# Window attention on one core: another order of the exponential, the copies and the text steps in ScalarE's list

**Trace summary.** The page is one execution under the profiler, slowest core; times in us unless marked ns, Lnnn a source line. Parts: engine busy times, 40 slices in busy tenths (PEclk is TensorE's granted clock), DMA queues, the critical chain, the costliest instruction groups (busy, mean ns, idle before and its releaser), DMA issues. The chain is left out here.

```text
span 1927.2 us, 44659 instructions
## 1 busy us (share of the span) xinstructions
PE 1571.4 (82%) x15704; PEld 625.1 (32%) x15704; DVE 1369.3 (71%) x1941; ACT 1346.1 (70%) x2676; POOL 1274.2 (66%) x1400
## 2 busy tenths in 40 slices
PE   7799997969999789767777777777766697799999
PEld 2355553326555423212222222222211122233332
DVE  5788895168888632889999999999999615612111
ACT  7688887668888675867766776766665477555555
POOL 5666574065676431699999999999998614444443
PEclk9799999989999998867767667776676699899999
DMA  2011100001010000566655556665555000122232
GB/s 80 13 23 21 21 16 2 1 5 26 19 21 19 7 1 1 120 142 140 134 122 120 122 129 133 136 133 126 120 120 119 23 1 0 35 61 67 67 70 46
DMA packets 94061, 123.30 MB, mean 64 GB/s; under 512 B 51040, under 2 KB 70816, under 8 KB 93600
## 3 DMA queue, kind: packets, MB, share of 16 engines
q1 hardware_dynamic: 93856, 120.58, 28.0%
HBM read 97.30 MB, written 17.23 MB: 59 GB/s over the span
## 5 line engine op out<-in xcount | busy, mean ns | idle before, releaser
L1507 POOL TENSOR_TENSOR mb_hc<-mb_hst,mb_crep 128x396 f32<-128x396 f32 x512 | 515.6, 1025 | 40.2 <-DVE mb_hst L1463 35.5
L1463 DVE TENSOR_TENSOR_SCAN mb_hst<-mb_da,mb_carry,mb_dr 128x396 f32<-128x396 f32 x448 | 514.4, 1149 | 0.0
L1327 ACT ACTIVATE mb_da<-mb_rep,a_t 128x396 f32<-128x396 f32 x512 | 304.8, 619 | 154.3 <-DVE mb_hst L1463 147.0
L1449 DVE TENSOR_TENSOR mb_dr<-mb_rep,mb_brep 128x396 f32<-128x396 f32 x512 | 336.5, 657 | 5.5 <-issue 5.5
L1277 PE MATMUL mb_ysum<-mb_hc,pack_mamba 128*32 128x396 f32 x1024 | 160.4, 710 | 108.9 <-POOL mb_hc L1507 108.3
L508 POOL TENSOR_TENSOR at_km<-at_kf,pack_base 128x784 f32<-128x784 f32 x128 | 195.7, 1534 | 69.7 <-ACT at_kf L744 69.7
L1710 ACT ACTIVATE me_hid<-me_ps,pack_moe 128x396 f32<-128x396 f32 x256 | 137.0, 587 | 122.1 <-PE me_ps L1644 122.1
L1698 POOL TENSOR_TENSOR me_xm<-y,me_spread 128x396 f32<-128x396 f32 x128 | 119.8, 937 | 137.5 <-PE me_ps L1644 122.5
L1265 PE MATMUL mb_brep<-mb_bc,pack_mamba 32*128 32x396 f32 x256 | 157.5, 704 | 31.3 <-DVE mb_dr L1449 30.6
L240 POOL TENSOR_TENSOR cn_sq<-cn_xs 128x396 f32<-128x396 f32 x82 | 69.4, 849 | 162.8 <-DVE cn_xs L212 162.2
L772 ACT ACTIVATE at_pt<-at_tp 98x512 f32<-98x512 f32 x256 | 137.6, 589 | 16.5 <-PE at_tp L620 15.9
(11 more groups left out here) (216 smaller groups left out, 3206.6 us busy)
## 6 DMA issues: line engine op xcount, KB each, us to landing
mb_rep<-dt_rows SPq DMA_DIRECT2D x128, 396.0 KB, 6.8
mb_crep<-c_rows SPq DMA_DIRECT2D x128, 198.0 KB, 8.6
dt_rows<-mb_dtu SPq DMA_DIRECT2D x32, 396.0 KB, 2.4
me_spread<-pick_rows SPq DMA_DIRECT2D x30, 396.0 KB, 5.2
at_xw<-at_xw SPq DMA_DIRECT2D x60, 98.0 KB, 2.6
out_dram<-me_tok SPq DMA_DIRECT2D x32, 99.0 KB
tx_w<-txt_w_dram SPq DMA_DIRECT2D x12, 129.0 KB, 2.4
pack_swin<-swin_dram SPq DMA_DIRECT2D x2, 649.5 KB, 5.6
```

The costliest lines, as they stand in the source:

```text
L1327: act.activation(da[:, g % DAB, :], rep[:, k % 2, w % 4, 0, :], ACT.Exp, scale=p["A"][:, w:w + 1]).then_inc(decay, 1)
L1449: dve.tensor_tensor(dr[g % DRB][:, :CH], rep[:, k % 2, w % 4, 1, :], brep[g4 % 2][:, :CH], ALU.mult).then_inc(driven, 1)
L1463: dve.tensor_tensor_scan(hst[:, g % HSB, :], da[:, g % DAB, :], dr[g % DRB][:, :CH], before, ALU.mult, ALU.add).then_inc(scanned, 1)
L1507: pool.tensor_tensor(hc[:, g % HCB, :], hst[:, g % HSB, :], crep[:, k % 2, w // 4, :], ALU.mult).then_inc(hc_done, 1)
```

**Old kernel.**

| what | value |
|---|---|
| time, median of 3 runs | 1927.45 us (1926.4 to 1927.45) |
| profiled execution, its own time | 1928.96 us |
| its span | 1927.2 us |
| busy over the span: PE, DVE, ACT, POOL | 82%, 71%, 70%, 66% |
| busy from 150 to 250 us, inside the first attention: PE, DVE, ACT, POOL | 90.81, 88.47, 88.28, 68.05 us |
| granted TensorE clock from 150 to 250 us | 1.00 |
| exponential of a quarter (L766, in that stretch) | 28, mean 861 ns |
| probability copy (L772, in that stretch) | 56, mean 589 ns |
| key copy (L744), query copy (L749), projection copy (L786) | 591, 598, 577 ns |
| four value copies of a chunk (L759) | 475 ns each |

**Reference program.**

```python
def _swin_block(x, p, shift, rpi, amask):
    ...
    qkv = (xw @ p['qkv_w'].T + p['qkv_b']).reshape(B_, N, 3, NH, HD).transpose(2, 0, 3, 1, 4)
    q, k, v = (qkv[0], qkv[1], qkv[2])
    attn = jnp.einsum('bhnd,bhmd->bhnm', q * SCALE, k)
    attn = attn + p['rpb'][rpi].transpose(2, 0, 1)[None]
    ...
    attn = jax.nn.softmax(attn, axis=-1)
    o = jnp.einsum('bhnm,bhmd->bhnd', attn, v).transpose(0, 2, 1, 3).reshape(B_, N, C)
    o = o @ p['proj_w'].T + p['proj_b']
    ...

for i in range(L):                       # text, L = 12
    h = layernorm(x, ln_g[i], ln_b[i])   # its rstd is the "text power"
    x = x + min_gru(h, W[i])
```

**Modification.** Only the order inside ScalarE's slot, and in its finish, is another. In every slot the exponential stands ahead of the two probability copies. The projection copy stands behind them, the text steps ahead of the value copies, and the key copy stands behind the exponential and the probability copies, directly ahead of the query copies. In slot 3 the reciprocals stand ahead of the text logarithm. No operation, size or buffer differs.

```diff
+                    if q % 2 == 1 and not is_first(c):
+                        reciprocals(c - 1, q // 2)
                     if q == 3:
                         text_from_bank(k, 4 * j + 3)
-                    if q == 0 and not within_first_two(c):
-                        proj_copy(j, c - 2)
-                    if q % 2 == 1 and not is_first(c):
-                        reciprocals(c - 1, q // 2)
+                    if not (is_first(c) and q == 0):
+                        exponential(*quarter_before(c, q))
                     if behind:
                         pt_copy(cb, qb, 0)
                         pt_copy(cb, qb, 1)
+                    if q == 0 and not within_first_two(c):
+                        proj_copy(j, c - 2)
+                    text_steps(k, 4 * j + q)
+                    if q == 0:
+                        vt_copy(j, c)
+                        text_affine(k, 4 * j)
                     if q == 1 and ahead:
                         k_copy(1 - j, c + 1)
-                    if not (is_first(c) and q == 0):
-                        exponential(*quarter_before(c, q))
-                    if q == 1 and ahead:
                         q_copies(1 - j, c + 1)
-                    if q == 0:
-                        vt_copy(j, c)
-                    text_steps(k, 4 * j + q)
-                    if q == 0:
-                        text_affine(k, 4 * j)
                     if q == 2:
                         text_from_bank(k, 4 * j + 1)
                     text_gates(k, 4 * j + q)
 
                 def finish():
-                    proj_copy(0, NCH - 2)
                     exponential(NCH - 1, 3)
                     pt_copy(NCH - 1, 2, 0)
                     pt_copy(NCH - 1, 2, 1)
+                    proj_copy(0, NCH - 2)
```

**Estimate beforehand.** In the window attentions no engine is full; TensorE, VectorE and ScalarE wait in a loop, ScalarE being waited for. Twelve text layers give 13 us, chunks without text 1 to 2: together 14 to 15, so 1913.5 us, range 1902 to 1925.

**Effect.** Change in run time: -0.3%.

| | kernel before | changed kernel |
|---|---|---|
| median of 20 runs each | 1929.49 us | 1924.06 us |
| ratio | 1 | 0.997 (95% interval 0.9961 to 0.9979) |
| span of the profiled execution | 1927.2 us | 1919.1 us |
| first to last division of the attentions, both together | 436.83 us | 432.06 us |

The change makes the kernel faster by 5.4 us, where 14 us had been forecast (from 1927.45 to 1913.5 us). The last row is read from the two traces (first and last start of VectorE's division, 92.35 to 308.11 and 441.54 to 662.61 us before, 93.25 to 305.87 and 439.94 to 659.38 us after): 4.8 us came from the attentions.

What follows compares the result with a forecast made beforehand.

Steps and rivals of the forecast that it cites:

- The text power in the shadow of the value products: ScalarE, text layers: power (0.33 us) and affine step's GpSimd wait (0.57 us) leave the reciprocal's path; about 0.8 us a layer.
- The key and query copies end as late as before: ScalarE's list: the same four operations precede the next score product, so these copies end no later; no cost counted.
- The other chunk of the pair is held by VectorE: Chunk before the division at 222.00 us: VectorE has almost no gap, so no gain was counted there.
- seven waits for the reciprocal: VectorE, 150 to 250 us: stands 12.4 us in seven waits, every second chunk, up to 2.9 us at once.
- The probability copies' wait, 0.3 us a pair: ScalarE: copies no longer directly follow the transposes, so their wait (0.36 us a chunk) should go; 0.3 us counted a pair.
- the prediction's opposing case: Exponentials wait for VectorE's subtraction, transposes start later: 0.3 us more in 32 chunks, about 1937 us; chance of slower 0.08.
- The chunks without text, 1 to 2 us: The eight chunks without text may give 0.2 us each, 1 to 2 us together.

**Why the prediction was right in its direction and wrong in its size.**

The forecast was 1913.5 us, 1902 to 1925, against a time before of 1927.45 us; the kernel takes 1924.06 us, within that range, but against the 1929.49 us that 20 runs of the kernel before gave, it gained 5.4 us of the 14 to 15 forecast. A pair of chunks with a text layer was to gain 1.1 us, all of it in one of the two chunks. That chunk did gain 1.32 us in the first attention and 0.88 us in the second; the other, put at nothing, lost 0.92 and 0.77 us.

**The main cause.** The change moves ScalarE's key copy behind the exponential and the probability copies. GpSimd masks that key and then works through a list without a gap over 0.11 us, which ends in the input of the text scan on VectorE: 9.65 us from mask to input. The later key copy moves that list by 0.75 us against VectorE's division, and the part of a text layer's two chunks that holds the scan grew from 13.67 to 14.59 us in the first attention and from 14.37 to 15.14 in the second. In the first attention part of the loss is a meeting: GpSimd's small step `tx_inv`, near the list's end, took 1.14 us during VectorE's subtraction, and 0.53 us before; net of the 0.36 us that the next step lost to the same subtraction before, that is 0.25 us more. With the key copy put ahead of the exponential and the probability copies and all else kept, that part took 13.66 us in the first attention and the kernel 1917.21 us. With the key copy moved later alone, it took 14.56 us and the kernel 1935.33 us. With GpSimd's residual addition taken out of that list and ScalarE's list as changed, it took 13.68 us and the kernel 1907.29 us; in the second attention this run's stretch, 13.67 us, is shorter than even the kernel before's, so its gain is not the key copy's cost alone.

**The text power in the shadow of the value products, 0.8 us a layer: right.** Moved alone it took 0.87 us off the chunk that holds it, and the kernel to 1914.76 us; taken back out of the change, the kernel was slower than before, 1932.46 us. Of the parts that were timed, it is the only one that makes the kernel faster by itself.

**"The key and query copies end as late as before": the step that failed.** It holds for the query copy, which ends 2.55 us after the division's start in both kernels. The key copy ended 1.33 us after it before, and 2.08 us in the changed kernel. The argument looked at who uses the two copies on TensorE, where the later one decides, and not at GpSimd, which uses the key copy alone; so the cost in the other chunk, 0.92 and 0.77 us a pair, was put at nothing.

**"The other chunk of the pair is held by VectorE": half the truth.** In the first attention VectorE had no gap in that chunk, but GpSimd had none over 0.11 us either: its last result came at 219.39 us and the scan started at 219.43. A chunk that two engines fill at once grows when either starts later. In the second attention, whose windows are cut into up to three parts and whose GpSimd work takes longer (residual 1.28 us for 0.98), GpSimd held it even before: the scan waited 0.61 us. The prediction also read seven waits for the reciprocal as one in every second chunk; four of them are (2.85 us each), and three of 0.33 us lie between.

**The probability copies' wait, 0.3 us a pair: wrong.** The exponential ahead of them was to take this wait away and to find its own input ready. Over the whole execution the copies waited 15.9 us for the transposes before and 15.8 us after; the exponential waited 18.8 us for VectorE's subtraction in addition, a wait that the prediction's opposing case had named. With the key copy late in both kernels and the text steps as before in both, moving the exponential ahead of these copies, and the projection copy behind them, left a pair of chunks as it was (29.54 us against 29.52, and 30.10 against 30.09 in the second attention). With the exponential and the key copy both ahead of the probability copies the ratio to the kernel before was 1.0001 (0.9984 to 1.0018): a pair gained 0.33 us in the first attention and lost 1.13 us in the second, where VectorE's subtraction met the mask of the sooner key copy and took 2.27 us.

**The second attention.** The forecast took it for a copy of the first. A pair of chunks gained 0.40 us in the first attention and 0.11 us in the second.

**The chunks without text, 1 to 2 us: a little less.** By the starts of the divisions in the two traces, from the first to the last of each attention, the stretches without text gained 0.9 us in all, and the twelve text layers 3.9 us where 13 had been forecast.

What stays open: the attentions of the two traces differ by 4.8 us and the medians by 5.4 us; the rest was not followed. The spans of the two traces differ by 8.1 us, but of this the part behind the last division, which the change leaves alone, makes 4.8 us (1264.6 to 1259.7 us). The exponential's place beside a key copy where the kernel before has it was not timed, nor were the projection copy and the reciprocals, which moved too, by themselves. Nor was it tried what the late key copy would cost if VectorE's subtraction and GpSimd's masks could not meet.

**What to carry to other kernels.**

When an operation moves later in a full engine's list, follow every engine that reads its result, also the one that is busy only 68% of the time: what counts is whether its list runs without a gap from there to the next thing that a full engine waits for. A chunk "held by" one engine should be checked for a second that ends at the same moment, since the gain of the one is then the loss of the other. A change of three moves is best timed as three changes: here one move brought more alone (1914.76 us) than all together (1924.06 us).

**What the runs showed of the hardware.**

VectorE's subtraction has two forms of the same size. With its large input in PSUM it took 0.96 to 0.98 us in all 64 executions of each of the two main traces. With both inputs in SBUF its median is 0.97 us too, but it took up to 2.19 us in the kernel before. In the changed kernel it took 1.38 us when it started 0.55 us before the end of a GpSimd mask, and in the kernel with the key copy ahead of the exponential 2.27 us when it started 1.44 us before such an end. In both cases the time over 0.97 us is that overlap less 0.14 us, and so it is, within 0.04 us, in all 92 such meetings with a mask in the eight traces. This is what it would be if the subtraction stands until the mask is through and then runs at its usual speed. The other side waits too: GpSimd's small step (`tx_inv`) takes 0.53 us when it starts ahead of the subtraction, and 1.14 us when it starts during it. The Trainium skill, "SBUF — State Buffer", section "Who interferes with whom", has the rule: a VectorE instruction with two SBUF inputs contends with a GpSimd instruction that reads SBUF, and the one that comes second blocks. The traces agree for the masks, and for `tx_inv` where it comes second. Where `tx_inv` came first, the subtraction lost little: started 0.42 us before its end, it took 1.01 us. The consequence was not expected here: with the key copy ahead of the exponential and the probability copies, the stretch that holds the text power grew by 0.12 us in the first attention of the changed kernel and by 1.31 us in the second, since the two engines' operations fall differently there.
